# First attention's last head group in two halves of queries: order of steps, product, normalisation, projection and residual add

## The edit

In the last group of the first attention the steps run query tile by query tile, both heads of a tile behind each other, where they ran head by head. The value projection of this group is made in its step 1 in place of step 7, into a buffer of its own. The product of group 6 comes in steps 3 and 5 in place of 3 and 6. In step 7 the first half (queries 0 to 255) of the last group's product is made, with its row-sum transposes. The row sums are spread, transposed, copied and multiplied half by half. Behind the last step come the projection of group 6, the projection of the first half, the second half's row-sum transposes, product and projection. The residual is added half by half, and the statistics of the next layer norm are taken by VectorE behind each half, ahead of the stage's end. The second attention keeps its order.

```diff
         def V0(n):
-            v = W1[:, 16 * WIN + n * S:16 * WIN + (n + 1) * S] if n < EARLY_V else gat[:, 0, :]
+            v = W1[:, 16 * WIN + n * S:16 * WIN + (n + 1) * S] if n < EARLY_V else gat[:, n // 7, :]
             return v.rearrange("p (k m) -> p k m", k=4)
...
         OT = gat[:, 2, :]
+        OT_LAST, RS_LAST = cosT[:, :], qcos[:, :]
         PP = scr[:, 0:4, :]
...
+        def ln_tiles(e, src, tiles):
+            for t in tiles:
+                last = e.bn_stats(st[:, t, :], src[:, t, :])
+            return last
...
         def ln_stats(e, ch, l, src, tiles):
-            for t in range(tiles):
-                last = e.bn_stats(st[:, t, :], src[:, t, :])
-            last.then_inc(s_st, 1)
+            if l != 2:
+                ln_tiles(e, src, range(tiles)).then_inc(s_st, 1)
             e.wait_ge(s_st, l + 1)
...
+        PV_LAST_AT = (3, 3, 5, 5)
         PV_AT, RSUMS_AT, RSUMS_COPY_AT, OUT_AT, Y_AT = (3, 3, 6, 6), 5, 6, 0, 2
...
-        LAST = tuple((((0, n // 2, 6), (n // 2, n, 4))) for n in (S, SO))
+        LAST = (((0, S // 2, 4), (S // 2, S, 6)), ((0, SO // 2, 6), (SO // 2, SO, 4)))
+        RSUM_LAST_BANK = (0, 5)
         RBW = (RB, RB1)
...
             return U % 2 if w == 0 or U < NU else (0, 1, 4)[U % 3]
...
+        def head_tile(w, n, u):
...
+            return (u % 2, u // 2) if (w, n) == (0, NB[0] - 1) else (u // QT[w], u % QT[w])
...
+        def last_step(w, q1):
...
+            return max(u for u in range(NU) if head_tile(w, NB[w] - 1, u)[1] < q1 // P)
...
             at(e, g_(w, "out_in_psum"), n - 1)
-            h, qt = u // QT[w], u % QT[w]
+            h, qt = head_tile(w, n, u)
             nk = width(w, u) // P
...
                     at(e, g_(w, "scores_ready"), U - 1 if w == 0 or U < NU else U - 2)
-                h, qt = u // QT[w], u % QT[w]
+                h, qt = head_tile(w, n, u)
                 q0 = qt * P
...
                     e.wait_ge(g_(0, "q_rotated"), min(n + 3, NB[0]))
+                if n == NB[0] - 1:
+                    e.wait_ge(g_(0, "v_ready"), n)
                 for t in range(TB):
...
                 rhs = wo1[:, n, :] if w == 1 else wo0[:, n, :]
+                lhs = OT_LAST if (w, n) == (0, NB[0] - 1) else OT
                 for t in tiles:
-                    last = e.matmul(PS[:, 7, t * P:(t + 1) * P], OT[:, t * P:(t + 1) * P], rhs,
+                    last = e.matmul(PS[:, 7, t * P:(t + 1) * P], lhs[:, t * P:(t + 1) * P], rhs,
                                     start=(n == 0 and t == 0), stop=(n == NB[w] - 1), skip_group_check=True)
                 last.then_inc(g_(w, "y_in_psum"), 1)
...
+            def pv_last(i):
+                q0, q1, bank = LAST[w][i]
+                for u in (last_step(w, q1), *DVE_EVAC[w]):
+                    wait_evac(e, w, (N - 1) * NU + u)
+                e.wait_ge(g_(w, "v_ready"), N)
+                if (w, i) != (0, 0):
+                    e.wait_ge(g_(w, "outT_ready"), N - 1)
+                M = P // HB[w]
+                nk = TB if w == 0 else KEYS[i] // P
+                for k in range(nk):
+                    for h in range(HB[w]):
+                        lhs = V0(N - 1)[:, k, M * h:M * h + M] if w == 0 else VS1[:, N - 1, k, h, :]
+                        last = e.matmul(PS[M * h:M * h + M, bank, 0:q1 - q0], lhs, PT[w][(N - 1) % 2][:, h, k, q0:q1],
+                                        start=(k == 0), stop=(k == nk - 1), skip_group_check=True)
+                last.then_inc(g_(w, "out_in_psum"), 1)
...
+            def rsums_last(i):
...
+                e.wait_ge(g_(0, "recip_spread"), N + i)
+                if i == 0:
+                    e.wait_ge(g_(0, "scores_ready"), N * NU - 1)
+                else:
+                    e.wait_ge(g_(0, "rsum_ready"), N - 1)
+                for t in range(2):
+                    last = e.transpose(PS[:, RSUM_LAST_BANK[i], t * P:(t + 1) * P], RB[:, 2 * i + t, :], ident[:, :])
+                last.then_inc(g_(0, "rsum_in_psum"), 1)
...
+            def y_last(i):
+                q0, q1, bank = LAST[w][i]
+                e.wait_ge(g_(w, "outT_ready"), N + i)
+                if (w, i) == (0, 1):
+                    e.wait_ge(s_x01, 1)
+                y_tiles(N - 1, range(q0 // P, q1 // P))
...
                             v_proj(2 + u // 2)
-                        if u == 7 and n >= EARLY_V:
+                        if u == (1 if n == N - 1 else 7) and n >= EARLY_V:
                             v_proj(n)
                     for k in range(4):
-                        if n >= 1 and u == PV_AT[k]:
+                        if n >= 1 and u == (PV_LAST_AT if (w, n) == (0, N - 1) else PV_AT)[k]:
                             pv(n - 1, k)
+                    if (w, n, u) == (0, N - 1, 7):
+                        pv_last(0)
+                        rsums_last(0)
                     if n >= 1 and u == RSUMS_AT:
...
             y(N - 2)
-
-            for i, (q0, q1, bank) in enumerate(LAST[w]):
-                for u in (max(v for v in range(NU) if v % QT[w] < q1 // P), *DVE_EVAC[w]):
-                    wait_evac(e, w, (N - 1) * NU + u)
-                e.wait_ge(g_(w, "v_ready"), N)
-                e.wait_ge(g_(w, "outT_ready"), N - 1)
-                M = P // HB[w]
-                nk = TB if w == 0 else KEYS[i] // P
-                for k in range(nk):
-                    for h in range(HB[w]):
-                        lhs = V0(N - 1)[:, k, M * h:M * h + M] if w == 0 else VS1[:, N - 1, k, h, :]
-                        last = e.matmul(PS[M * h:M * h + M, bank, 0:q1 - q0], lhs, PT[w][(N - 1) % 2][:, h, k, q0:q1],
-                                        start=(k == 0), stop=(k == nk - 1), skip_group_check=True)
-                last.then_inc(g_(w, "out_in_psum"), 1)
-                if i == 0:
-                    rsums(N - 1)
-            for i, (q0, q1, bank) in enumerate(LAST[w]):
-                e.wait_ge(g_(w, "outT_ready"), N + i)
-                y_tiles(N - 1, range(q0 // P, q1 // P))
+            if w == 0:
+                y_last(0)
+                rsums_last(1)
+                pv_last(1)
+                y_last(1)
+            else:
+                pv_last(0)
+                rsums(N - 1)
+                pv_last(1)
+                y_last(0)
+                y_last(1)
...
+            def rsums_last(i):
+                e.wait_ge(g_(0, "rsum_in_psum"), N + i)
+                q0, q1, bank = LAST[0][i]
+                e.activation(RS_LAST[:, q0:q1], PS[:, RSUM_LAST_BANK[i], 0:q1 - q0], ACT.Copy).then_inc(g_(0, "rsum_ready"), 1)
...
             def v_copy(n):
-                if n > EARLY_V:
+                if n == NB[0] - 1:
...
+                    wait_stacked(e, 1, n)
+                elif n > EARLY_V:
...
                             v_copy(n - 1)
+                        if (n, u) == (N - 1, 2):
+                            v_copy(n)
                         if n == 0 and u in (2, 4):
...
                 evac(e, w, N - 1, u)
-                if w == 0 and u == NU - 2:
-                    v_copy(N - 1)
-            rsums(N - 1)
+                if (w, u) == (0, NU - 2):
+                    rsums_last(0)
+            if w == 0:
+                rsums_last(1)
+            else:
+                rsums(N - 1)
...
                 if w == 0:
-                    h, qt = u // TB, u % TB
+                    h, qt = head_tile(0, n, u)
                     u0 = 3 * P - P * qt
...
                     evac(e, w, N - 1, v)
-            for u in range(NU - ns, NU):
-                e.wait_ge(g_(w, "exp_ready"), (N - 1) * NU + u + 1)
-                recip(N - 1, u)
-            out_t(N - 2)
-            for i, (q0, q1, bank) in enumerate(LAST[w]):
+            def recip_rest():
+                for u in range(NU - ns, NU):
+                    e.wait_ge(g_(w, "exp_ready"), (N - 1) * NU + u + 1)
+                    recip(N - 1, u)
...
+            def out_last(i):
+                q0, q1, bank = LAST[w][i]
                 e.wait_ge(g_(w, "out_in_psum"), N + i)
-                e.wait_ge(g_(w, "rsum_ready"), N)
-                e.wait_ge(g_(w, "y_in_psum"), N - 1)
-                e.tensor_tensor(OT[:, q0:q1], PS[:, bank, 0:q1 - q0], RS[:, q0:q1], ALU.mult).then_inc(g_(w, "outT_ready"), 1)
-            if w == 1:
-
+                if w == 0:
+                    e.wait_ge(g_(0, "rsum_ready"), N + i)
+                    e.tensor_tensor(OT_LAST[:, q0:q1], PS[:, bank, 0:q1 - q0], RS_LAST[:, q0:q1], ALU.mult).then_inc(g_(0, "outT_ready"), 1)
+                else:
+                    e.wait_ge(g_(1, "rsum_ready"), N)
+                    e.wait_ge(g_(1, "y_in_psum"), N - 1)
+                    e.tensor_tensor(OT[:, q0:q1], PS[:, bank, 0:q1 - q0], RS[:, q0:q1], ALU.mult).then_inc(g_(1, "outT_ready"), 1)
...
+            if w == 0:
+                out_t(N - 2)
+                recip_rest()
+                out_last(0)
+                for i in range(2):
+                    if i == 1:
```

(33 more changed lines are left out.)

## The computation

```python
x = x + 0.5 * ffn0(layernorm(x))                    # mixture of experts
# first attention: 16 heads of 64, 512 positions, model width 128
q, k, v = split(layernorm(x) @ qkv_w.T)             # rotary embedding on q and k
kb = -p * log1p(a * abs(pos_k - pos_q))
attn = softmax(q @ k.T * SCALE + kb)
x = x + (attn @ v) @ out_w.T
x = x + 0.5 * ffn0(layernorm(x))                    # the same experts again
x = x + 0.5 * ffn1(layernorm(x))                    # FP4 feed-forward
x = x + attn1(layernorm(x))                         # 16 heads of 8, causal
x = x + 0.5 * ffn1(layernorm(x))
```

## The kernel as it stood

| | before |
|---|---|
| median of 3 runs | 322.65 us (321.9 to 355.58) |
| profiled execution, its time / span of its slowest core | 325.15 us / 323.4 us |
| granted TensorE clock of that core, whole span / from 176 to 227.6 us | 0.947 / 1.00 |
| TensorE busy from 183.0 to 190.0 us | 7.00 of 7.00 us |
| TensorE busy from 193.2 to 198.9 us | 5.60 of 5.70 us |
| DMA share from 198.9 to 210.9 us | 0.99 |
| eviction of one step's transposes on ScalarE, line 803, mean | 0.59 us |
| matmul of the probability transposes, line 893, in the chain, four of them | 0.44 us |

### Profiler output for the unedited kernel

How to read it: one execution, slowest core, us unless ns; L and a number is a source line. 1 busy time by engine, 2 the same in 40 slices (tenths; PEclk the granted TensorE clock), 3 DMA queues, 4 the chain that set the end, 5 groups by cost and what they waited for, 6 DMA issues and landing times.

```text
span 323.4 us, 6549 instructions; the slowest of 8 cores (318.7 to 323.4 us)
## 1 busy us (share of the span) xinstructions
PE 284.1 (88%) x2349; PEld 198.5 (61%) x2349; DVE 208.4 (64%) x626; ACT 192.3 (59%) x426; POOL 71.7 (22%) x78
## 2 busy tenths in 40 slices
PE   4854778699979999999999998999989898998875
PEld 1621346574555756666675775848869767765754
DVE  3492373248777868586754434884798579777594
ACT  4530793248697877969697773400522557999511
POOL 6000000006553534525250110000005214300012
PEclk9995558789999999999999999999999999999999
DMA  7999999700784929697789999940200000000000
GB/s 169 315 329 348 330 330 314 255 1 27 152 151 85 172 70 205 159 223 144 183 164 311 286 337 343 343 171 4 83 1 2 0 1 2 0 2 2 2 2 16
DMA packets 14614, 48.80 MB, mean 151 GB/s; under 512 B 2198, under 2 KB 4566, under 8 KB 10486
## 3 DMA queue, kind: packets, MB, share of 16 engines
q1 hardware_dynamic: 14390, 48.26, 53.0%
q10 hardware_dynamic: 192, 0.12, 0.3%
HBM read 37.23 MB, written 0.13 MB: 116 GB/s over the span
## 4 chain that ended last, share of the span: by engine, by line
PE 61%; DVE 13%; DMA 11%; SPq 6%; issue 4%; ACT 3%; POOL 1%; POOLq 0%; DVEq 0%; ACTq 0%
DMA W<-in_w 11%; PE PS L893 11%; PE PS L910 9%; PE PS L269 5%; SPq L1408 5%; PE PS L845 4%; PE PS L846 4%; PE PS L866 4%; PE PS L940 3%; PE PS L316 3%; PE PS L299 2%; PE PS L839 2%; SPq L1404 2%; PE PS L1025 2%; PE PS L873 2%
## 5 line engine op out<-in xcount | busy, mean ns | idle before, releaser
L1049 ACT ACTIVATE scr<-SS,nmax 128x512 f32<-128x512 f32 (+1 forms) x96 | 65.6, 684 | 10.4 <-DVE nmax L1180 10.3
L893 PE MATMUL PS<-ident,scr 128*128 128x128 f32 x352 | 55.2, 276 | 1.4 <-ACT scr L1049 0.6
L893 PEld LDWEIGHTS PS<-ident,scr 128*128 128x128 f32 x352 | 41.1, 140 | 24.1 <-issue 17.5
L269 PE MATMUL PS<-ident 128*128 128x128 f32 x344 | 47.5, 290 | 3.2 <-DVEq L219 1.6
L269 PEld LDWEIGHTS PS<-ident 128*128 128x128 f32 x344 | 44.5, 203 | 6.6 <-DVEq L219 2.1
L1180 DVE CUSTOM_DVE_ANT_0 SS<-PS,W 128x512 f32<-128x512 f32 x64 | 43.4, 678 | 0.9 <-PE PS L839 0.7
L1160 DVE RECIPROCAL rsum<-sums 128x1 f32<-128x1 f32 x96 | 15.4, 162 | 28.9 <-PE PS L846 15.4
L299 PE MATMUL PS<-W,mTm 128*8 128x256 f32 x256 | 17.8, 425 | 9.3 <-DMA W<-in_w 8.5
L316 PE MATMUL PS<-W,hTm 128*8 128x128 f32 x512 | 19.9, 316 | 6.3 <-DMA W<-in_w 5.9
L803 ACT ACTIVATE PT_odd<-PS 128x512 f32<-128x512 f32 x32 | 18.9, 591 | 8.6 <-PE PS L893 8.6
L803 ACT ACTIVATE PT_even<-PS 128x512 f32<-128x512 f32 x32 | 18.9, 590 | 8.6 <-PE PS L893 8.6
(11 more groups left out here) (242 smaller groups left out, 550.1 us busy)
## 6 DMA issues: line engine op xcount, KB each, us to landing
W<-in_w SPq DMA_DIRECT2D x32, 1024.0 KB, 16.1
KH_odd<-gat SPq DMA_DIRECT2D x16, 128.0 KB, 3.2
KL_odd<-low_bits SPq DMA_DIRECT2D x16, 128.0 KB, 3.8
wqkv<-in_wqkv SPq DMA_DIRECT2D x1, 1536.0 KB, 39.0
KH_even<-gat SPq DMA_DIRECT2D x12, 128.0 KB, 3.2
KL_even<-low_bits SPq DMA_DIRECT2D x12, 128.0 KB, 4.0
QS_odd<-scr SPq DMA_DIRECT2D x8, 128.0 KB, 4.1
QS_odd<-low_bits SPq DMA_DIRECT2D x8, 128.0 KB, 4.2
```

The costliest lines, as they stand in the source:

```text
L269: e.matmul(PS[:, bank, 0:P], ident[:, :], ident[:, :], start=True, stop=True)
L893: last = e.transpose(PS[:, 2 + u % 2, k * P:(k + 1) * P], PP[:, u % 4, k * P:(k + 1) * P], ident[:, :])
L1049: e.activation(PP[:, u % 4, 0:wd_], scaled(U)[:, 0:wd_], ACT.Exp, bias=nmax[:, u % 4:u % 4 + 1], scale=-1.0, accum_out=sums[:, u % 4:u % 4 ...
```

## Expected

TensorE was taken to set the pace where the change acts. The terms 0.44 + 2.2 - 2.07 gave 0.5 to 0.6 us lost, perhaps 0.3 more by one wait: 323.3 us, range 321.3 to 325.0 us.

## Timing with the edit

New time over old: 1.0069, so slower.

| | before | after |
|---|---|---|
| median time | 322.76 us (4 runs; 322.65 us without the one of 355.58 us) | 324.78 us (324.34 to 324.97, 4 runs) |
| ratio to before, 95% interval | | 1.0069 [1.0046, 1.0093] |
| profiled execution, its time / span of its slowest core | 325.15 / 323.4 us | 324.83 / 323.1 us |
| TensorE busy on that core, 192 to 200 us | 7.17 of 8.00 us | 6.23 of 8.00 us |
| granted clock of that core, 176 to 227.6 us | 1.00 | 1.00 |

The kernel became slower by 2.0 us by the medians and by 2.2 us by the ratio, clear of noise and far within 2%.

What follows compares the result with a forecast made beforehand.

Steps and rivals of the forecast that it cites:

- a new wait: Ahead of the first half's projection, TensorE may wait for an eviction, a row-sum copy and a VectorE product: 0.3 us.
- The change moves matmuls and removes none, so only TensorE's idle time can change.: Where the change acts, TensorE is busy throughout up to 190 us, so only its idle time at the end can change.
- The first half's projection comes before the last product: 0.44 us, and a new wait of 0.3 us.: End of the first attention: the last product ends about 0.44 us later, and a wait may add 0.3 us.
- About 2.2 us from the last product to the next stage, where it was 2.07.: After the last product: bare normalisation 0.42, projection 0.6, add 0.42, statistics 0.44; with latency and hand-overs about 2.2 us.
- Statistics and normalised input earlier are not on the path.: Next stage: no gain, since the first normalised tile was there near 201.8 us and its transpose came only at 202.29.
- The strongest way to the other side: The last group's new order closes waits hidden by modelled matmul ends, saving about 1.5 us: 321.2 us; no chance given.

## Looking back

### Why the prediction held in direction and range, and missed half the size

**Forecast: 323.3 us, 0.5 to 0.6 us slower, perhaps 0.3 more by a new wait, range 321.3 to 325.0. Measured: 324.78 against 322.76 us, 2.0 us slower.** The direction held, and for the reason given. The range held by 0.2 us only, and that was luck: the time was brought near its upper end by falls of TensorE's clock, for which the forecast had no term. The main cause of the measured loss is that the tail of the group, where TensorE had just enough other work to hide VectorE's steps, was cut into halves that are done one behind the other. With only the tail put back as it was, the stretch from the first score product to the matmuls behind the experts was 151.4 to 151.9 us, as in the kernel before (151.3 to 151.8); with the whole change it was 152.3 to 152.8 us on cores that kept their clock. This is 1.0 us of the 2.0.

**"The change moves matmuls and removes none, so only TensorE's idle time can change."** Half right. TensorE is busy 6.23 of 8.00 us at the end of the stage where it was busy 7.17, and this decided the direction. But its rate can change too: on two of eight cores in the trace of after the next matmuls ran at half the clock for 3.4 us.

**"The first half's projection comes before the last product: 0.44 us, and a new wait of 0.3 us."** Right: 0.44 us, and a wait of 0.33 us for an eviction, a row-sum copy and a product on VectorE.

**"About 2.2 us from the last product to the next stage, where it was 2.07."** Under-sized: 2.39 us. The statistics of two tiles took 0.49 us and not half of four tiles' 0.87, and each hand-over between engines cost a little.

**The value projection's move and the new order of steps.** The forecast gave them no price. The projection met a PSUM bank that ScalarE had not yet emptied. With the new order kept and the old tail, the stretch was 0.1 us longer than before; from the first to the last score product 0.1 to 0.2 us was lost.

**"Statistics and normalised input earlier are not on the path."** Wrong, in the kernel's favour. The first normalised tile was compared with the first transpose; the fourth tile, ready at 202.65 us, had held up the four transposes (0.74 us for 0.44 us of work). Earlier statistics gave 0.3 us back: with the statistics alone moved behind the stage's end again, the transposes took 0.74 us again. Ahead of the stage's end they cost 0.49 us, though, so in sum they lose: moved back, they made the stretch 0.2 to 0.3 us shorter. Terms with their measured sizes, in the order in which they came: 0.15 + 0.33 + 0.44 + 0.32 - 0.3 is 0.94 us, against a growth of the stretch of 1.0 us on cores that kept their clock. The forecast of 0.5 to 0.6 us with its 0.3 us for the wait is 0.8 to 0.9 us, so it was nearly right on such cores.

**What is missing is a term for what the waits do to TensorE's clock.** Three waits in 6 us, 2.3 us in all where the kernel before had two of 1.2 us together, left the granted clock at 1.00 on nine of twelve cores and brought it to 0.50 for 3.4 us on three, right behind the waits; a core that fell lost 1.6 to 1.7 us more. With dummy matmuls in all the waits none of eight cores fell, and the kernel took 1.0027 [0.9993, 1.0060] times the time of before, in place of 1.0069 [1.0046, 1.0093]; these intervals overlap. The spans of the cores say the same more clearly: the upper quartile was 1.0 us above before with the waits filled and 1.8 us above with the change, on another occasion. With nothing of the change, but some 1.65 us more idle time ahead of the next stage, four of eight cores fell, where none of eight did before, and the time was 1.0080 [1.0047, 1.0113] times before. By "TensorE: Matmul & The Clock Gate" of the Trainium skill, Part 1, the clock falls back after idle time; here the falls came behind waits of 0.33, 0.59 and 1.36 us, and on some cores only. That idle time makes cores fall is shown; that these three waits do is likely, from 3 of 12 cores against 0 of 22 with shorter or filled waits. Which of the three matters most is open.

**How about 1.0 us in each core and 1.65 in some make 2.0 in the time.** The time is that of the slowest of eight cores. If each core falls in one execution of four (3 of 12 traced), nine in ten executions have one that does; this is an estimate, and the count is small. It is not the whole of it: in the profiled execution the two slowest cores had kept the clock in this stage and had started late, at 74.1 and 74.3 us. They had fallen earlier, with a granted clock of 0.84 from 50 to 72 us, in a part that the change does not touch and where a core of the kernel before had 0.83. Timed again, the change was 1.6 us over before (1.0050, interval 0.9997 to 1.0103), its cores 1.4 us in the mean (320.4 against 319.05). So of the 2.0 us, 1.0 us is shown core by core, some tenths to one are the clock behind the tail, and the rest may be scatter of the start.

**The strongest way to the other side**, that the new order of the group closes hidden waits and saves 1.5 us, did not come. With the new order kept and the old tail, the stretch was 0.1 us longer than before. That kernel's time was 0.9964 [0.9938, 0.9990] times before, but its median core's span was the same, 318.75 against 318.7 us. Fewer of its cores were far above their median; why is open.

### What to carry to other kernels

Splitting the end of a stage into halves pays only if the second half's steps on the other engines still have work of the bottleneck engine beside them: count the engine's work that stands behind the last product, and do not spend it ahead. Before calling an earlier input worthless, compare the last of its tiles with its reader, and not the first. Where a change adds waits of even some tenths of a microsecond to a busy TensorE, look at the granted clock of every core right behind them, and compare a stretch core by core, since the span of the slowest core can hide the loss. Dummy matmuls inside the waits are worth a try: here eight of them lengthened nothing, and none of eight traced cores fell.

### What the runs showed of the hardware

- The granted clock fell to 0.50 for 3.4 us on 3 of 12 cores after waits of 0.33, 0.59 and 1.36 us within about 6 us. After 0.36 us and one wait of 2.5 us it fell on 4 of 8 cores, for 3.4 us on one and 6.8 us on three. On the other cores, with the same instructions and the same waits, it stayed at 1.00. Cores of one execution differ in this.
- With 0.33, 0.59 and 0.83 us of waits (the statistics behind the stage's end) no core fell, 0 of 8; with all three waits filled 0 of 8, with the last one alone filled 0 of 6.
- When the granted clock fell to 0.50 after 0.9 us of them, four passes of 512 columns took 2.90 us, against 1.99 us at 1.00.
- Five chained statistics instructions of one tile took 1.61 us, 0.32 each, where four unchained ones took 0.87, 0.22 each.
